# Softmax's division moved behind the context product, and context placed after two projection units

## What was changed

The exponential takes a bias of ln(2^14), and p is turned undivided. The sum and its reciprocal are formed beside that; the reciprocal is turned too (`recT`), and GpSimd multiplies the turned context by it, token by head, ahead of the residual. The two halves of p go where the halves of k lay. GpSimd places the low half of v for quadrants 2 and 3. TensorE does context after two units, and three units follow it; VectorE and ScalarE change the order of their evacuations accordingly.

```diff
@@ gpsimd step
-                pool.wait_ge(S["srec_d"], j + 1)
-                p3 = prob.rearrange("p (t g) -> p t g", g=32)
-                g.tensor_tensor(out=p3, in0=p3, in1=srec[:, :, None].broadcast_to([P, 32, 32]), op=ALU.mult)                    .then_inc(S["pnorm"], 1)
+                pool.wait_ge(S["scores"], 2 * j + 2)
+                pool.wait_ge(S["v_lo"], j + 1)
+                for r in (2, 3):
+                    q = slice(32 * r, 32 * r + 32)
+                    pool.sem_inc(S["held_p"], 1)
+                    g.tensor_copy(diag[q, 1, :, q], v_lo[q, :].rearrange("p (t b) -> p t b", b=32))\
+                        .then_inc(S["dvp_lo"], 1)
+                    pool.wait_ge(S["dvp_lo"], 2 * j + r - 1)
                 if text:
                     pool.wait_ge(S["row_out"], 16 * j)
                     gather(j + 2)
                 if tok:
                     sv_gen(j - (NTEXT - 3))
+                pool.wait_ge(S["ctxT"], j + 1)
+                pool.wait_ge(S["srec_d"], j + 1)
+                p3 = pT.rearrange("p (h d) -> p h d", d=32)
+                g.tensor_tensor(out=p3, in0=p3, in1=recT[:, :, None].broadcast_to([P, 32, 32]), op=ALU.mult)\
+                    .then_inc(S["pnorm"], 1)
@@ vector step
                 dve.wait_ge(S["sexp"], j + 1)
+                v.transpose(pT, prob).then_inc(S["pT_d"], 1)
                 v.tensor_reduce(ssum[:, :], p3, AX.X, ALU.add).then_inc(S["ssum_d"], 1)
+                dve.wait_ge(S["p_hi"], j + 1)
+                v.tensor_tensor(pT2[:, 1, :], pT, pT2[:, 0, :], ALU.subtract).then_inc(S["p_lo"], 1)
                 dve.wait_ge(S["ssum_d"], 2 * j + 1)
                 v.reciprocal(ssum[:, :], ssum[:, :]).then_inc(S["ssum_d"], 1)
                 dve.wait_ge(S["ssum_d"], 2 * j + 2)
-                v.tensor_scalar(srec[:, :], ssum[:, :], P_SCALE, None, ALU.mult).then_inc(S["srec_d"], 1)
-
+                v.transpose(recT, srec[:, :]).then_inc(S["srec_d"], 1)
                 if more:
                     evac(j + 1, 0)
-                dve.wait_ge(S["pnorm"], j + 1)
-                v.transpose(pT, prob).then_inc(S["pT_d"], 1)
-                dve.wait_ge(S["p_hi"], j + 1)
-                v.tensor_tensor(pT2[:, 1, :], pT, pT2[:, 0, :], ALU.subtract).then_inc(S["p_lo"], 1)
-                if more:
                     evac(j + 1, 1)
                     add_bias(j + 1, 0)
-                if make:
-                    first_norm(j + 2, (s + 2) % 3, ready, count)
-                if more:
                     low_q(j + 1)
-                    dve.wait_ge(S["dv_lo"], G * (j + 1))
-                    evac(j + 1, 2)
 ...
                 v.transpose(pT.rearrange("p (h d) -> p h d", d=32),
                             xn.rearrange("p (t h) -> p h t", h=32)).then_inc(S["ctxT"], 1)
-                dve.wait_ge(S["ctxT"], j + 1)
+                if make:
+                    first_norm(j + 2, (s + 2) % 3, ready, count)
+                if more:
+                    dve.wait_ge(S["dv_lo"], 2 * (j + 1))
+                    dve.wait_ge(S["dvp_lo"], 2 * (j + 1))
+                    evac(j + 1, 2)
+                dve.wait_ge(S["pnorm"], j + 1)
                 v.scalar_tensor_tensor(h_buf[s], pT, fac[:, 4:5], h_buf[s], ALU.mult, ALU.add).then_inc(S["resid"], 1)
@@ scalar step
-                a.activation(prob, prob, ACT.Exp, scale=fac[:, 3:4]).then_inc(S["sexp"], 1)
-                place_v_hi(j, (2, 3))
+                a.activation(prob, prob, ACT.Exp, scale=fac[:, 3:4], bias=p_bits).then_inc(S["sexp"], 1)
+                place_v_hi(j, (2,))
+                act.wait_ge(S["pT_d"], j + 1)
+                a.activation(pT2[:, 0, :], pT, ACT.Copy).then_inc(S["p_hi"], 1)
+                place_v_hi(j, (3,))
+                place_v_lo(j, (0, 1))
                 if tok:
                     h_evac(j - (NTEXT - 2), (s + 2) % 3, j)
-                place_v_lo(j, (0,))
-                act.wait_ge(S["pT_d"], j + 1)
-                a.activation(pT2[:, 0, :], pT, ACT.Copy).then_inc(S["p_hi"], 1)
-                place_v_lo(j, (1, 2, 3))
+                cross(j, "ctx_ps", xn, "c_cross")
                 if more:
                     high_q(j + 1)
-                cross(j, "ctx_ps", xn, "c_cross")
-                if more:
                     place_q_hi(j + 1)
@@ tensor step
-                    for u in range(3):
+                    for u in range(2):
                         project(j + 1, u, None if first else 2 * j - 1)
                 pe.wait_ge(S["dv_hi"], G * (j + 1))
-                pe.wait_ge(S["dv_lo"], G * (j + 1))
+                pe.wait_ge(S["dv_lo"], 2 * (j + 1))
+                pe.wait_ge(S["dvp_lo"], 2 * (j + 1))
                 pe.wait_ge(S["p_lo"], j + 1)
                 pe.wait_ge(S["s_both"], 2 * j + 2)
                 attend(pT2, "ctx_ps")
                 if more:
+                    project(j + 1, 2)
                     project(j + 1, 3)
                     project(j + 1, 4)
```

More of the change, by code:

```diff
@@ L94, in build_kernel @@
         powers = sb("powers", [P, 3], F32)
-        neg_half, plus_half, half_pi = (powers[:, k:k + 1] for k in range(3))
+        neg_half, p_bits, half_pi = (powers[:, k:k + 1] for k in range(3))
         stat = sb("stat", [P, 2, 12], F32)
@@ L107, in build_kernel @@
         ssq = hsf[:, 0:4 * NQ].rearrange("p (n k) -> p n k", n=4)
+        recT = hsf[:, 0:32]
         peak, spot = hsf[:, 16:17], hsf[:, 24:32]
@@ L130, in build_kernel @@
         prob = view(D)
-        pT2 = prob.bitcast(F16).rearrange("p (s e) -> p s e", s=2)
         kT2_words = view(D)
         kT2 = kT2_words.bitcast(F16).rearrange("p (s e) -> p s e", s=2)
+        pT2 = kT2
         diag_words = view(4 * D)
@@ L187, in build_kernel @@
         sv_done tokgen_ps h_tok stat1 rstd1 xn1 x1t_ps x1_hi x1_lo
-        proj evac biased k_hi k_lo q_hi q_lo v_hi v_lo dq_hi dq_lo dv_hi dv_lo
+        proj evac biased k_hi k_lo q_hi q_lo v_hi v_lo dq_hi dq_lo dv_hi dv_lo dvp_lo
         scores s_cross s_both smax_d ssub sexp ssum_d srec_d pnorm pT_d p_hi p_lo
@@ L257, in _ @@
             g.memset(half_pi, 0.5 * 3.141592653589793)
+            g.memset(p_bits, 9.704060527839234)
             g.memset(ones, 1.0).then_inc(S["neg"], 1)
@@ L642, in _ @@
                                         ALU.mult, ALU.mult))
-            link(v.tensor_scalar(fac[:, 4:5], down[:, 2:3], back / P_SCALE, None, ALU.mult))
+            link(v.tensor_scalar(fac[:, 4:5], down[:, 2:3], back, None, ALU.mult))
             link(v.tensor_scalar(fac[:, 6:7], down[:, 4:5], 1 / X_SCALE, None, ALU.mult))
```

## The program it belongs to

```python
h = concatenate([ssm(x), embed(x_txt)], axis=1)
n = layernorm(h)
q, k, v = ((n @ w.T + b).reshape(B, S, 32, 32) for w, b in ((wq, bq), (wk, bk), (wv, bv)))
scores = einsum('bshd,bstd->bsht', q, k) / sqrt(32)
probs = softmax(scores, axis=-1)
h = h + einsum('bsht,bstd->bshd', probs, v).reshape(B, S, 1024)
n = layernorm(h)
weights, sel = top_k(softmax(n @ gate_W.T), 2)          # 8 experts of rank 8
h = h + n @ W_base.T + moe_lora(n, weights, sel, A, B)
```

## The kernel as it stood

| what | value |
|---|---|
| median of 3 runs | 2535.84 us |
| the profiled execution: its own time | 2535.35 us |
| its span in the profile | 2533.5 us |
| TensorE matmul busy | 2419.7 us (96%), mean granted clock 0.985 |
| VectorE busy | 1899.8 us (75%) |
| ScalarE busy | 1432.0 us (57%) |
| GpSimd busy | 637.3 us (25%) |
| the chain that ended last | PE 72%, DVE 14%, issue 9%, ACT 3%, POOL 2% |
| low half of p (VectorE, line 681) at 1537.89 us, while GpSimd works | 2.02 us |
| the same operation at 2497.01 us, GpSimd idle | 1.23 us |

### One profiled run, no edit

How to read it: one execution, slowest core, us unless ns; L and a number is a source line. 1 busy time by engine, 2 the same in 40 slices (tenths; PEclk the granted TensorE clock), 3 DMA queues, 4 the chain that set the end, 5 groups by cost and what they waited for, 6 DMA issues and landing times.

```text
span 2533.5 us, 44647 instructions
## 1 busy us (share of the span) xinstructions
PE 2419.7 (96%) x18052; PEld 1256.7 (50%) x18052; DVE 1899.8 (75%) x2724; ACT 1432.0 (57%) x1584; POOL 637.3 (25%) x700
## 2 busy tenths in 40 slices
PE   3689999999999999999999999999999999999995
PEld 1245555455555555555555555555555555555553
DVE  6677777777777777777777777777777777777774
ACT  4756666665555555555555555555555555555552
POOL 1014544541102321132113211321132113211200
PEclk9799999999999999999999999999999999999997
DMA  7000000001000000000000000000000000000000
GB/s 306 1 17 22 21 34 30 21 21 38 17 20 29 12 15 12 20 12 15 12 20 12 15 12 20 12 15 12 20 12 14 12 20 12 14 12 20 8 9 17
DMA packets 21782, 60.71 MB, mean 24 GB/s; under 512 B 2929, under 2 KB 11249, under 8 KB 20721
## 3 DMA queue, kind: packets, MB, share of 16 engines
q1 hardware_dynamic: 19440, 51.89, 5.4%
q0 software_dynamic: 2304, 8.39, 1.0%
HBM read 32.75 MB, written 27.53 MB: 24 GB/s over the span
## 4 chain that ended last, share of the span: by engine, by line
PE 72%; DVE 14%; issue 9%; ACT 3%; POOL 2%; DMA 1%; DVEq 0%; POOLq 0%; ACTq 0%
PE pj L965 59%; PE ps_a L973 4%; PE ps_t L959 3%; PE ps_t L951 2%; DVE area L512 2%; PE ps_a L974 2%; DVE stat L492 2%; PE pj L1086 1%; PE ps_a L1065 1%; DVE area L698 1%; POOL area L399 1%; DVE area L593 1%; DVE area L517 1%; DVE area L701 1%; DVE area L679 1%
## 5 line engine op out<-in xcount | busy, mean ns | idle before, releaser
L965 PE MATMUL pj<-area 128*128 128x512 f16 x9216 | 2036.9, 381 | 24.8 <-DVE area L593 17.0
L965 PEld LDWEIGHTS pj<-area 128*128 128x128 f16 x9216 | 892.3, 98 | 1084.8 <-issue 47.0
L399 POOL TENSOR_TENSOR area<-area,smax 128x1024 f32<-128x1024 f32 x48 | 91.8, 1913 | 1292.1 <-DVE smax L674 1292.1
L840 ACT ACTIVATE area<-d_hi 32x1024 f16<-32x1024 f16 x384 | 403.2, 1050 | 7.3
L840 ACT ACTIVATE area<-area 32x1024 f16<-32x1024 f16 x380 | 400.6, 1054 | 9.4
L512 DVE STREAM_TRANSPOSE area<-pj 128x512 f32<-128x512 f32 x288 | 307.9, 1070 | 23.8 <-PE pj L965 15.7
L517 DVE SCALAR_TENSOR_TENSOR area<-area,biasT 128x1024 f32<-128x1024 f32 x144 | 205.6, 1428 | 5.2
L825 ACT ACTIVATE area<-ps_a 128x512 f32<-128x512 f32 x192 | 114.6, 597 | 165.1 <-PE ps_a L974 165.1
L653 DVE SCALAR_TENSOR_TENSOR area<-pj,fac,area 128x512 f32<-128x512 f32 x96 | 67.7, 747 | 179.0 <-PE pj L1086 179.0
L929 ACT ACTIVATE hsT<-ps_a 128x128 f16<-128x128 f16 x48 | 13.3, 277 | 324.6 <-PE ps_a L1081 324.6
L973 PE MATMUL ps_a<-area 128*128 128x64 f16 x3072 | 182.8, 190 | 14.6 <-ACT area L840 14.6
(11 more groups left out here) (170 smaller groups left out, 2199.3 us busy)
## 6 DMA issues: line engine op xcount, KB each, us to landing
out_rows<-area SPq DMA_DIRECT2D x48, 512.0 KB, 2.6
area<-in_wq SPq DMA_DIRECT2D x2, 2048.0 KB, 13.5
area<-in_wk SPq DMA_DIRECT2D x2, 2048.0 KB, 24.4
area<-in_wv SPq DMA_DIRECT2D x2, 2048.0 KB, 33.7
area<-in_wb SPq DMA_DIRECT2D x2, 2048.0 KB, 41.9
area<-in_craw SPq DMA_DIRECT2D x32, 128.0 KB, 2.1
power_tables<-area SPq DMA_DIRECT2D x8, 288.0 KB, 2.1
area<-power_tables SPq DMA_DIRECT2D x32, 72.0 KB, 1.9
```

The costliest lines, as they stand in the source:

```text
L399: g.tensor_tensor(out=p3, in0=p3, in1=srec[:, :, None].broadcast_to([P, 32, 32]), op=ALU.mult) .then_inc(S["pnorm"], 1)
L840: a.activation(diag[q, part, :, q], src[q, :].rearrange("p (t b) -> p t b", b=32), ACT.Copy)\
L965: ins = t.matmul(dst, xT[:, x, k, :], w[:, k, y, HALF * half:HALF * (half + 1)], start=(k == 0 and a == 0), stop=(stop and k == KC - 1 and ...
```

## Forecast, written ahead of the run

TensorE was taken as the limit, busy 948.75 of 950 us in image steps; −8 (text-step x2 waits) + 6 (text-step context waits) − 2 (last step) was given as about −3 us, so 2532.8 us, 8 in 10 between 2526 and 2542.

## Timing with the edit

New time over old: 0.9982, so close to no change.

| | before | after |
|---|---|---|
| median of 13 runs | 2535.25 us (2533.66 to 2536.21) | 2530.34 us (2529.09 to 2531.65) |
| ratio, 95% interval | 1 | 0.9982 [0.9974, 0.9989] |
| span of the profiled execution | 2533.5 us | 2528.4 us |
| TensorE matmul busy | 2419.7 us | 2410.6 us |
| VectorE, ScalarE, GpSimd busy | 1899.8, 1432.0, 637.3 us | 1856.3, 1341.4, 707.2 us |

A forecast was written before the change was run, and what follows sets the result against it.

The forecast's parts named there:

- the image steps: Image steps: TensorE busy 948.75 of 950 us, hardly waits; an earlier context can save nothing, only open a new wait.
- the text steps: Text steps: most of 8.7 us of waits for x2's low half go; context too early for ScalarE, about +6 us.
- −8 + 6 − 2: Whole kernel: text-step x2 waits saved, text-step context waits added, last step saved; given as about −3 us.
- no new wait ahead of context in image steps: Image steps, ahead of context: ScalarE ends near 1537.2, two units near 1538.9; slack about 1.7 us, no new wait.
- the x2 waits there: Text steps: transposes wait 13 times for x2's low half; a third unit behind context removes most of 8.7 us.
- context comes 0.2 to 0.9 us too early for ScalarE: Text steps, lacking 1.9 us of token generation: context waits for ScalarE in 14 steps, about +6 us.
- a fear that did not come true: Image steps: GpSimd working beside the subtraction of the maximum may cost 0.8 us of the slack ahead of context.
- The last step: Last step, whose context waits 14.6 us for the placed v: −1.7 us in all.
- its two terms: Last step: about 3.8 us less ahead of context, 2.1 us more behind it.

## Looking back

### Why the prediction was right in its number and wrong in its parts

The forecast was 2532.8 us, between 2526 and 2542; the time is 2530.34 us (2535.25 before). The main cause of the gain is a wait of 0.29 us in every image step that no list of waits shows: its end took 8.84 us off the profiled execution, which became 5.1 us shorter in all, as text steps 1 to 13 became 2.4 us longer and the start 1.85 us. The direction and the range held, but two terms of the forecast missed, the image steps (put at nothing) by 9 us and the text steps (put at −2) by 4 us, in opposite directions. That the number came out so near is luck: the misses, and 2.5 us of losses in the start and in the step before the last that were not forecast, nearly cancel. The sum itself was added up wrongly, too: −8 + 6 − 2 is −4, not −3.

**Image steps: wrong, and here lies the main cause.** It was said that TensorE hardly waits there (948.75 us busy of 950) and that an earlier context can save nothing. In fact every image step held a wait of 0.29 us for the low half of x2 (the rows of the second normalization, turned) ahead of the second transposes (those of the rows after next, which overwrite the buffer that this half is read from). Its removal took steps 14 to 44 from 50.66 to 50.37 us each, 8.84 us together, more than the whole gain. The busy share hid it because a matmul's span reaches past the start of the next one. The timeline of the kernel before shows it all the same:

```profile
1506.27 5.34 PE L965 MATMUL pj<-area 128*128 128x512 f16 x24
...
1510.34 1.21 DVE L505 TENSOR_TENSOR area<-ps_t,area 128x1024 f16<-128x1024 f32 x1
...
1511.68 0.86 PEld L959 LDWEIGHTS ps_t<-const_sb,area 128*128 128x128 f32 x8 [0.56 <-issue]
1511.68 1.09 PE L959 MATMUL ps_t<-const_sb,area 128*128 128x128 f32 x8
```

The low half ends at 1511.55 and the transposes start 0.13 us later. The matmuls before them seem to last until 1511.61, so only 0.07 us look idle. But the weight load, which starts 0.22 us ahead of its matmul where nothing holds it up (the rows after the change, below), stood for 0.56 us, put down to "issue". After the change the same place reads:

```profile
1557.20 5.34 PE L974 MATMUL pj<-area 128*128 128x512 f16 x24
...
1560.65 1.21 DVE L517 TENSOR_TENSOR area<-ps_t,area 128x1024 f16<-128x1024 f32 x1
...
1562.16 1.01 PEld L968 LDWEIGHTS ps_t<-const_sb,area 128*128 128x128 f32 x8
1562.38 1.04 PE L968 MATMUL ps_t<-const_sb,area 128*128 128x128 f32 x8
```

Now the low half is done at 1561.86, the weights go in at 1562.16 and the matmuls overlap the tail of the unit (5.34 us from 1557.20). The chain from context to x2 is longer now, but it has three units to run beside and ends in time, by 0.30 us. That this wait is the cause is shown by a run that did nothing but move one evacuation of 1.07 us behind the low half in the kernel before: its image steps took 50.37 us too, and the kernel 2515.87 us. The trace before held the hint: step 45, the third from the end and the first beside which GpSimd makes no image rows any more, was 50.37 us long already. The Trainium skill's page "Perfetto Trace Analysis", section "Identifying the Most-Contended Engine", warns that the busy share of matmuls says little about how close TensorE is to its limit, since they are pipelined; this trace agrees, with 0.29 us lost in every image step at a busy share of 99.9%.

**Context after two units needs the shorter chain.** It was said that the change opens no new wait ahead of context in image steps, with 1.7 us to spare; 1.6 us were left (ScalarE done at 1537.6, two units at 1539.2), and no wait of TensorE is listed from 900 to 2400 us. With context after two units but the division left in front, the kernel took 2747.89 us: context waited 2.36 us a step for ScalarE's placements. With only TensorE's order of the changed kernel put back, context after three units, it took 2794.95 us: the next units waited about 3.6 us a step for a PSUM buffer that VectorE empties only behind context. That second run keeps VectorE's new order, so it does not show what moving the division is worth by itself. Nor were the division and the two placements of v that went to GpSimd tried apart. By an estimate from the two traces both are needed: with the division still in front, the low half of p would end at 1539.9 as before, a microsecond behind two units (1538.9); with two placements of 1.07 us more on ScalarE, it would end near 1539.7 instead of 1537.6, half a microsecond behind two units (1539.2).

**Text steps: the mechanism was right, the size too small.** It was said that the x2 waits there (8.7 us) go, and that context comes 0.2 to 0.9 us too early for ScalarE, +6 us. Both happened. In a run that removed the x2 wait alone, steps 1 to 13 became 10.3 us shorter, more than the 8 forecast; but against that run the changed kernel is 12.7 us longer there, twice the forecast 6, with 11.7 us of listed waits of context in 12 steps. So steps 1 to 13 became 2.4 us longer together instead of 2 us shorter. With one placement of 1.05 us left out of the computation the kernel took 2519.43 us and text steps fell by about 0.7 us, so ScalarE is what context waits for. The size was missed where GpSimd builds tables (49.75 to 49.9 us a step against 49.08 without): there GpSimd's two copies of v begin about a microsecond later against VectorE's subtraction than in the other text steps (1.4 instead of 2.45 us ahead of it), the second overlaps it, and it stretches this subtraction of the maximum, which ScalarE's exponential waits for. The timeline of such a step:

```profile
378.67 1.03 POOL L404 COPY area<-area 32x1024 f16<-32x1024 f16 x1 [0.17 <-POOL area L404]
378.87 1.92 DVE L680 TENSOR_TENSOR area<-area,smax 128x1024 f32<-128x1024 f32 x1
...
387.80 0.20 PE L982 MATMUL ps_a<-area 128*128 128x64 f16 x1 [1.21 <-ACT area L850]
```

The subtraction takes 1.92 us here and 1.23 us in a later text step, where the copies are done before it starts. Against 48.40 us, the shortest text step of any run, these steps were 0.99 us longer in the kernel before (0.87 us of it went when the x2 wait alone was removed) and are about 1.4 us longer in the changed one.

**The subtraction in image steps: a fear that did not come true.** 0.8 us of the slack ahead of context were set aside for GpSimd working beside it. The subtraction took 1.23 us in all 30 image steps from 900 to 2400 us, and GpSimd's product was stretched instead: VectorE had started first. In step 14 GpSimd started first and VectorE took 1.98 us; that step lasted 50.37 us like the others, so there the slack held the stretch.

```profile
824.12 1.04 POOL L362 TENSOR_TENSOR area<-area 128x512 f32<-128x512 f32 x1
824.26 1.98 DVE L680 TENSOR_TENSOR area<-area,smax 128x1024 f32<-128x1024 f32 x1
...
1529.49 1.23 DVE L680 TENSOR_TENSOR area<-area,smax 128x1024 f32<-128x1024 f32 x1
1529.53 2.09 POOL L362 TENSOR_TENSOR area<-area 128x512 f32<-128x512 f32 x1 [0.26 <-POOL area L404]
1531.58 1.04 POOL L363 TENSOR_TENSOR area<-area 128x512 f32<-128x512 f32 x1
```

The Trainium skill's page "SBUF — State Buffer", section "SBUF: two separate sides", says that a VectorE operation with two inputs in SBUF and a GpSimd operation that reads SBUF exclude one another, and that the one that starts first keeps the port for its whole length. The trace of the changed kernel agrees at both places: with 0.04 us of lead for VectorE, GpSimd took 2.09 instead of 1.04 us, and with 0.20 us of lead for GpSimd's copy in the text step, VectorE took 1.92 instead of 1.23 us.

**Ends.** The last step was forecast at −1.7 us and gave −1.16; its two terms came out, as the wait of context fell from 14.6 to 10.8 us and the wait behind it, for the rows of the second normalization, grew from 8.2 to 10.3. The step before the last cost +0.64 us, not forecast; it lost that again (47.52 us) with the one placement left out, so it is context waiting for ScalarE too. The start, not forecast either, cost +1.85 us up to step 0. Its context waits 11.2 us for the placed v, where step 0 of the kernel before waited 7.7 us for a PSUM buffer; the placement left out did not shorten it, and its cause stays open.

### What to carry to other kernels

When one engine is over 99% busy by its records, measure the distance between two like instructions of neighbouring steps, and compare it with the shortest step of the same kind in the run: a step that lacks some work beside it may show what a hidden wait costs. Then look at the weight loads: here their idle time (0.56 us) showed the wait, and that of the matmuls (0.07 us) hid it. Before softmax is rebuilt to shorten a chain, ask which short instruction stands ahead of the awaited one without need: moving a single evacuation gave 19.7 us here, the larger change 4.9 us.

### What the runs showed of the hardware that had not been expected

In the kernel before with only context moved to after two units, a wait of 2.36 us in TensorE was followed by a granted clock of 0.50 (1.2 GHz) for the next 3 us, the context and the start of the unit behind it, after 2.4 GHz ahead of the wait. In the changed kernel with context put back to after three units, a wait of 3.56 us was followed by 0.50 for some 5.5 us, and by a unit of 8.10 us instead of 5.34. The waits of up to 1.2 us in the text steps of the changed kernel left the clock at 1.00 (253 to 850 us). So the two kernels with half the change lost more than their waits: at 54.61 us, an image step of the first is 4.24 us longer than 50.37, with 2.7 us of listed waits.
